# Quantised feed-forward layer: the largest weighted h of a row, found in two halves instead of one pass

### What is the reference?

```python
def activation_quant(x, num_bits=8):
    ...
    s = qp / jnp.clip(jnp.max(jnp.abs(xf), axis=-1, keepdims=True), EPS, None)
    return (jnp.clip(jnp.round(xf * s), qn, qp) / s).astype(x.dtype)
...
h = jax.nn.silu(bit_linear(x, w_gate)) * bit_linear(x, w_up)
h = rms_norm(h, ln_weight)
return bit_linear(h, w_down)
```

### Which lines change?

The peak of a tile is found over two halves of 1,024 columns. The first half is reduced at the end of the tile's own period, behind the last `gated` quarter. The second half is reduced where the whole was reduced before. A new elementwise maximum of the two results stands behind the addition to x.

```diff
+        h_peaks = sb("h_peaks", [P, 2, 2])
...
-            def find_peak(n):
-                dve.wait_ge(hw_done, n * NB + NB)
-                chain.step(dve.tensor_reduce(h_all[:, n % 2:n % 2 + 1], hw[:, n % 2, :], AX.X, ALU.max, apply_absolute_value=True))
+            def find_peak(n, half):
+                dve.wait_ge(hw_done, n * NB + 2 * half + 2)
+                chain.step(dve.tensor_reduce(h_peaks[:, n % 2, half:half + 1], hw[:, n % 2, half * F // 2:(half + 1) * F // 2], AX.X, ALU.max,
+                                             apply_absolute_value=True))
+
+            def larger_peak(n):
+                chain.wait()
+                chain.step(dve.tensor_tensor(h_all[:, n % 2:n % 2 + 1], h_peaks[:, n % 2, 0:1], h_peaks[:, n % 2, 1:2], ALU.max))
...
                 if tile(n):
                     gated(n, 0)
                 if tile(n - 1):
-                    find_peak(n - 1)
+                    find_peak(n - 1, 1)
                 if tile(n):
                     gated(n, 1)
                 if tile(n - 3):
                     add_to_x(n - 3)
                 if tile(n - 1):
+                    larger_peak(n - 1)
                     invert_deviation(n - 1)
                     find_scales(n - 1)
...
                 if tile(n):
                     gated(n, 3)
+                if tile(n):
+                    find_peak(n, 0)
```

### What does the profiler show before the change?

The page is one execution under the profiler, slowest core; times in us unless marked ns, Lnnn a source line. Parts: engine busy times, 40 slices in busy tenths (PEclk is TensorE's granted clock), DMA queues, the critical chain, the costliest instruction groups (busy, mean ns, idle before and its releaser), DMA issues. The chain is left out here.

```text
span 2313.3 us, 43017 instructions
## 1 busy us (share of the span) xinstructions
PE 2162.3 (93%) x17901; PEld 1801.3 (78%) x17918; DVE 1305.5 (56%) x2227; ACT 1078.7 (47%) x1882; POOL 670.7 (29%) x679
## 2 busy tenths in 40 slices
PE   6899998699969999999999999999889999899996
PEld 4666676344459999999999999999677877799996
DVE  7666776377764445444444445454454545677774
ACT  4687533377744444333343344333345553415553
POOL 3111110255412222111111111221245453124664
PEclk9999999799989999999999999999889999999998
DMA  6454202100022223222223123221000000247996
GB/s 254 147 184 128 83 2 110 55 1 1 1 109 81 112 92 117 77 108 74 92 92 110 61 69 135 74 83 55 24 1 2 2 2 29 83 173 234 275 281 112
DMA packets 46497, 215.29 MB, mean 93 GB/s; under 512 B 6112, under 2 KB 6112, under 8 KB 31840
## 3 DMA queue, kind: packets, MB, share of 16 engines
q1 hardware_dynamic: 29536, 139.13, 16.6%
q0 software_dynamic: 16768, 73.41, 11.2%
HBM read 169.00 MB, written 43.52 MB: 92 GB/s over the span
## 5 line engine op out<-in xcount | busy, mean ns | idle before, releaser
L231 POOL TENSOR_TENSOR c_prob<-c_prob,c_inv_mass 128x512 f32<-128x512 f32 x128 | 130.4, 1037 | 358.1 <-DVE c_inv_mass L223 358.1
L213 ACT ACTIVATE c_prob<-c_s_ps,c_neg_peak 128x256 f32<-128x256 f32 x256 | 117.8, 473 | 177.8 <-DVE c_neg_peak L205 177.8
L50 PE MATMUL c_ring<-bc_xt,bc_wq_hi 128*128 128x256 f32 x512 | 148.6, 290 | 1.5 <-DVE bc_xt L1972 1.5
L50 PE MATMUL c_ring<-c_ctx,c_w_hi 128*128 128x256 f32 x512 | 145.6, 284 | 1.9 <-DVE c_qt_lo L1964 1.9
L52 PE MATMUL c_ring<-bc_xt,bc_wq_lo 128*128 128x256 f32 x512 | 145.8, 285 | 0.0
L51 PE MATMUL c_ring<-bc_xt,bc_wq_hi 128*128 128x256 f32 x512 | 145.7, 285 | 0.0
L51 PE MATMUL c_ring<-c_ctx,c_w_hi 128*128 128x256 f32 x512 | 143.4, 280 | 0.0
L52 PE MATMUL c_ring<-c_ctx,c_w_lo 128*128 128x256 f32 x512 | 143.0, 279 | 0.0
L1686 POOL DMA_DIRECT2D c_ctx<-kept_scratch x24 | 13.2, 550 | 346.7 <-PE c_ring L52 346.7
L1186 POOL TENSOR_TENSOR b_hw<-b_h,b_lnw 128x512 f32<-128x512 f32 x64 | 80.6, 1271 | 86.7 <-DVE b_h L1354 86.7
L3042 POOL DMA_INDIRECT out<-el_r,e_target x44 | 83.5, 1898 | 74.7 <-DMA out<-el_r,e_target 59.9
(11 more groups left out here) (547 smaller groups left out, 7129.8 us busy)
## 6 DMA issues: line engine op xcount, KB each, us to landing
x_res<-b_w SPq DMA_DIRECT2D x48, 512.0 KB, 4.8
bc_xt<-kept_scratch POOLq DMA_DIRECT2D x24, 1024.0 KB, 5.1
c_ctx<-kept_scratch POOLq DMA_DIRECT2D x24, 1024.0 KB, 5.3
e_raw<-e_w SPq DMA_DIRECT2D x15, 1536.0 KB
bc_raw<-c_w SPq DMA_DIRECT2D x16, 1024.0 KB, 5.3
h_res<-e_w SPq DMA_DIRECT2D x7, 1536.0 KB
kept_scratch<-bc_xt SPq DMA_DIRECT2D x8, 1024.0 KB, 3.9
kept_scratch<-c_ctx SPq DMA_DIRECT2D x8, 1024.0 KB, 3.9
```

What stands on the lines that cost most here:

```text
L50: pe.matmul(out, lhs[0], rhs[1], start=first, stop=False)
L213: ins = act.activation(self.prob[:, u % 2, j, :], self.s_ps[:, j, :], ACT.Exp, bias=self.neg_peak[:, u % 2, j:j + 1], accum_out=self.mass[ ...
L231: pool.tensor_tensor(part, part, self.inv_mass[:, u % 2, js].unsqueeze(2).to_broadcast([P, 2, SEQ]), ALU.mult).then_inc(self.prob_done, 1)
```

### How long did it take before?

| what | value |
|---|---|
| median of 3 runs | 2313.41 us (2310.81 to 2313.84) |
| profiled execution, its own time | 2315.0 us |
| its span | 2313.3 us |
| busy share PE, DVE, ACT, POOL | 93%, 56%, 47%, 29% |
| the peak's reduction (L1359) | 16 times, 2273 to 2286 ns, from 461.6 to 642.2 us |
| window 548 to 561 us: PE, DVE, ACT, POOL busy | 12.37, 9.87, 9.27, 6.33 us of 13.00; granted clock 1.00 |
| rounding of h (L1297 on ACT) in that period | began at 552.46 us, 2.00 us, after 2.59 us of idle time that ended with `h_scale` |
| last weighting on POOL (L1186) before the peak of 546.15 us | 541.57 to 544.09 us |

### What was expected?

A ring through VectorE and ScalarE was taken to bound the changed layer. About 0.97 us for each of 16 reductions, 15.5 us, less 1 us for TensorE and edges, gave 2313.4 - 14.5 = 2298.9 us; predicted 2299, range 2294 to 2305.

### Faster or slower?

Run time stayed within half a per cent, down by 0.33%.

| | before | after |
|---|---|---|
| median of 20 runs | 2313.78 us (2308.80 to 2322.64) | 2307.91 us (2301.54 to 2319.24) |
| ratio of the two, 95% interval | | 0.9967 [0.9956, 0.9977] |
| span of the profiled execution | 2313.3 us | 2303.8 us |
| quantised layer, from the layer norm's first row (`b_xn`) to the next layer's first transposed x (`bc_xt`) | 441.54 to 663.16 = 221.62 us | 441.12 to 654.44 = 213.32 us |
| first quarter of tile 1 to that of tile 15, 14 periods | 460.95 to 631.94 = 170.99 us | 460.05 to 624.56 = 164.51 us |

The ratio means 7.6 us less (5.3 to 10.2); the two medians as they stand differ by 5.9 us, inside that interval. The forecast was 14.5 us less, 2299 us with 2294 to 2305 us as its range. The two traces show 8.3 us less within the layer. Of these, 0.5 us lies ahead of the first quarter of tile 1, where the change takes nothing off, and 7.8 us behind it.

A forecast was written before the change was run, and what follows sets the result against it.

The forecast's parts named there:

- the price of the merge: VectorE's added one-element maximum of the two peaks: 0.07 us per tile, the spacing of two such independent steps.
- The net: Per reduction in the quantised layer: about 0.97 us less for each of 16, the last included, or 15.5 us.
- The ring: Changed layer: VectorE and ScalarE in turn set the 13.37 us period; time removed between first quarter and scales shortens it.
- The reduction's halves: VectorE's peak reduction, 2.28 us: 1.07 us leaves the path; the first half's 1.21 us falls into 2.74 us waiting for Silu.
- The cap by TensorE: TensorE becomes almost saturated, with roughly 1.7 us of lead; 1 us taken off for this and the first and last periods.
- The clock: Denser matmuls lower the grant from 1.00 to 0.9 over 190 us; TensorE sets the pace, near 2320 us; slower 0.02.
- The last tile passed its gain on: At the layer's end: all 14.5 us is passed on, since the next layer's start follows the last tile.

### Why was the prediction wrong?

The forecast was 2299 us, 14.5 us less than before, with 2294 to 2305 us as the range. The measured median was 2307.91 us and the ratio 0.9967 [0.9956, 0.9977], which is 7.6 us less. The direction was right; the size was about half.

**The main cause.** The new merge of the two peaks, a `tensor_tensor` on one element per partition, was placed where GpSimd is multiplying h by the norm's weight, and it stood still until that multiply ended. It took 0.76 us in the median instead of 0.15, in 13 of 16 tiles more than 0.3 us, 7.7 us of waiting in all. With nothing changed but the merge's form, a `tensor_scalar` that takes the second peak as a scalar operand, it took 0.205 us each time, the layer fell from 213.3 to 204.6 us, and the kernel took 2294.02 us, ratio 0.9899 [0.9860, 0.9937]. With one `tensor_tensor` per tile added to the kernel before, at the same place and with nothing else, the layer grew by 9.75 us and the kernel took 2324.36 us. With the merge's `tensor_tensor` moved behind the inverse deviation, where GpSimd's multiply had mostly ended, it took 0.16 us in 15 of 16 tiles, the layer 206.9 us and the kernel 2300.53 us. In the changed kernel each of the 13 long merges ended 0.01 to 0.02 us after the multiply under which it had begun. The Trainium skill says in "SBUF — State Buffer", section "Who interferes with whom", that a VectorE instruction with two SBUF inputs contends with a GpSimd instruction that reads SBUF, and that what they share is an exclusive lock. The traces agree with it in all 13.

**The step that failed** is the price of the merge. The prediction said: "The maximum adds an independent one-element step, and two such steps start 0.07 us apart." The two steps read for it were `tensor_scalar`s with one tensor input. Their price was given to an instruction with two, which on this path cost 0.66 to 0.72 us from its start to the next in 12 of 16 tiles. The net of "about 0.97 us for each of 16 reductions" became 0.46 us per period (170.99 less 164.51 us over 14). Even the `tensor_scalar` form costs 0.12 us and not 0.07. The net was also subtracted a little wrong: 2.28 less 1.21 less 0.07 is 1.00 us and not 0.97, which changes nothing in the outcome.

The measured terms add up. The halves take 1.065 us off the path (2.274 less 1.209 us, the medians) 16 times, 17.0 us. The 16 merges put 8.9 us back, each counted from its start to the next step's. That would leave 8.2 us, if all of it were passed on. From the first quarter of tile 1 to the layer's end 7.8 us were measured, and the difference has the size of the one period that waited for TensorE, told below.

The wait could be read in the trace before the change. Earlier in the program a VectorE step with two SBUF inputs, on two elements, took 0.16 us in two places and 1.14 to 1.24 us in the six where it met a GpSimd `tensor_tensor`, and ended just behind it, here at 324.00 us against 323.99 us:

```profile
L964 DVE SCALAR_TENSOR_TENSOR a_q_var<-a_q_sum,a_eps x8: 160/1154/1243, 32.2 to 368.0; 128x2 f32<-128x2 f32 x8
```

```profile
321.46 2.53 POOL L496 TENSOR_TENSOR x_res<-x_res,a_row 128x512 f32<-128x512 f32 x2 [21.99 <-DVE a_xn L938]
...
322.76 1.24 DVE L964 SCALAR_TENSOR_TENSOR a_q_var<-a_q_sum,a_eps 128x2 f32<-128x2 f32 x1 [0.79 <-ACT a_junk L806]
```

**The ring was right.** The period is set by VectorE and ScalarE in turn, and what leaves the stretch between the first quarter and the scales comes off it. With the merge as a `tensor_scalar`, 14 periods took 158.18 us, 12.81 us less than before, 0.92 us each against the 0.97 us claimed.

**The reduction's halves were right.** The prediction put one half of the reduction into idle time and left the other on the path. There 2.28 us became 1.21 us. The other 1.21 us fell into VectorE's wait for Silu, which shrank from 2.74 to 1.61 us and cost nothing.

**The cap by TensorE was small, as forecast.** 1 us had been taken off for it and for the edges. In the changed kernel it bound once: the first quarter of tile 4 waited 2.56 us, and for TensorE's product, where the same wait before was 3.32 us and for Silu. The period that ended with it took 11.59 us against 11.57 us before, while the later ones of its kind became 0.35 us shorter. With the scalar operand TensorE was busy 60.00 of 60 us, from 500 to 560 us. A merge at 0.12 us would give 0.95 us each, 13.3 us over 14 periods, and 12.8 us were measured. Most of the missing 0.5 us lies in that same period, which took 10.99 us, 0.58 us less than before; that TensorE held it there too isn't shown.

**The clock didn't turn against it.** A fall of the granted clock under denser matmuls was the strongest way to a slower kernel. It stayed at 1.00 from 500 to 620 us in every kernel, also with TensorE full. At the layer's end it was low before the change (0.61 from 645 to 652 us) and low after it (0.57 from 634 to 641 us in a second trace of the changed kernel), so it doesn't explain a difference between the two.

**The last tile passed its gain on,** as forecast: the next layer's first transposed x came 8.7 us earlier by the span's clock, 0.4 us of which had come before the layer. From the first quarter of tile 15 to there the time fell from 31.22 to 29.88 us.

### What carries over to other kernels?

A tiny VectorE instruction isn't priced by its size but by what it may have to wait for: price it from a row of the same form, with as many SBUF inputs, that runs under the same GpSimd work. Where a merge of two per-partition values is needed, pass one of them as the scalar operand, or place it where GpSimd is idle. In a trace such a wait shows as length and not as idle time, so look at the least and the greatest length of a one-element group before its mean.

### What did the runs show of the hardware that was not expected?

**The granted clock at the layer's end differed between the kernels.** With the scalar operand the layer was 8.73 us shorter than in the second trace of the changed kernel, 6.3 us of it in the 14 periods, 0.3 us ahead of them and 2.1 us behind the first quarter of tile 15. TensorE's down projection of tile 14 is there. In the changed kernel it took 6.46 us, in the one with the scalar operand 3.63 us, although both stood idle for about the same time before it:

```profile
634.27 6.46 PE L1245 MATMUL b_d_ps<-ab_wq,b_hqt 128*128 128x512 bf16 x16 [2.07 <-DVE x_res L1395]
```

```profile
627.39 3.63 PE L1245 MATMUL b_d_ps<-ab_wq,b_hqt 128*128 128x512 bf16 x16 [2.04 <-DVE x_res L1395]
```

The windows over these two stretches (length; busy time and instructions of PE, PEld, DVE, ACT, POOL; granted clock; DMA share; GB/s):

```profile
634.00:641.00 7.00, 6.73 (x24) 2.73 (x25) 3.48 (x17) 4.61 (x3) 0.12 (x1) 0.57 0.00 1
```

```profile
626.00:631.00 5.00, 3.61 (x16) 1.48 (x16) 4.42 (x17) 2.76 (x5) 0.00 (x0) 1.00 0.00 0
```

The clock was near the lower of its two levels (1.2 GHz) for most of the one and at the upper (2.4 GHz) throughout the other. Before the fall TensorE had small gaps in each period and one of 1.55 us ahead of tile 14's transposes; in the other kernel it had been full. The other traces go the same way: in the kernel before and in the one with a `tensor_tensor` per tile added to it, both with gaps, these matmuls took about 6 us, and with the merge's `tensor_tensor` moved behind the inverse deviation, where TensorE was busy 59.84 of 60 us, 3.63 us. Which of the gaps tips it wasn't tried. From the first quarter of tile 15 to these matmuls the scalar operand saved 0.6 us (11.81 to 11.23), which is the last stalled merge; from their start to the layer's end it saved 1.5 us (18.07 to 16.53), and that is what the clock can be worth. It is no part of the 7.7 us that the stalled merges took.

**The surplus with the scalar operand isn't the ring's.** That kernel's layer was 17.1 us shorter than before, more than the 14.5 us forecast. 12.8 us are the 14 periods and 3.5 us lie behind the first quarter of tile 15, with the 1.5 us of the clock in them. The other 0.8 us lie ahead of the first quarter of tile 1. There the kernel before with a `tensor_tensor` per tile added, which saves nothing, was 0.45 us shorter than the kernel before too (18.96 against 19.41 us); the cause of that wasn't looked for.

**One-element and four-element steps differ.** `tensor_scalar`s on one element ran at 0.14 to 0.27 us beneath GpSimd's multiplies, while one on four elements at the layer's end (`bc_var`) took 3.19 us before (653.06 to 656.25, against a multiply of 651.71 to 656.22 us) and 2.98 us after (644.55 to 647.53), ending with the multiply of 642.98 to 647.50 us. So one tensor input isn't always enough to be free of GpSimd; what makes the difference wasn't tried.

**Not every GpSimd instruction is waited for.** In the kernel before, a `tensor_tensor` of VectorE on two elements with its inputs in SBUF began at 1991.15 us, under a GpSimd `iota` of 1991.10 to 1991.46 us, whose row names no input, and took 0.16 us.
